# A graph layer's h W2: rows by small products, or W2 as the stationary side and a turn outside TensorE

## The edit

`make_z` now takes W2 as the stationary side and 512 columns of h, which gives z transposed in PSUM (`z_t`). VectorE turns it in squares of 32 x 32 into `squares` after chunk 7, sixteen SBUF transfers (four each beside the loads of chunks 11 to 14) lay its rows in `row_in`, and ScalarE and VectorE split it from there after chunk 15. `squares` and `row_in`, which layer 1 uses in the same way, get places of their own from the start, two of the raw weight buffers lie in `squares`, and the identity is loaded in layer 1.

```diff
-    ROWS_READY_AT = ROWS_AT + RING
+    TURN_Z_AT = ROWS_AT + RING
+    MOVE_Z_AT = 11
+    Z_AT = CHUNKS - 1
...
-        rows = ps("rows", [P, TILES, D])
+        z_t = ps("z_t", [P, HALVES, BLOCK])
...
+            def move_squares(i, landed):
+                for q in range(P // QUAD):
                     at = row_in[q * QUAD:(q + 1) * QUAD].rearrange("r t (f i c) -> r t f i c",
                                                                    f=HALVES, c=QUAD)
                     squared = squares[i * QUAD:(i + 1) * QUAD, :, :, q * QUAD:(q + 1) * QUAD]
-                    sp.dma_start(at[:, :, :, i, :], squared).then_inc(row_landed, 16)
+                    sp.dma_start(at[:, :, :, i, :], squared).then_inc(landed, 16)
+
+            def move_z(b, i):
+                if i == 0:
+                    sp.wait_ge(z_squares_ready, HALVES * (b + 1))
+                    if not isinstance(b, int) or b:
+                        sp.wait_ge(z_lo_ready, b)
+                move_squares(i, z_landed)
...
+                    if of_h is not None and c in range(MOVE_Z_AT, MOVE_Z_AT + P // QUAD):
+                        move_z(of_h, c - MOVE_Z_AT)
...
             def z_high(b):
-                act.wait_ge(feat_used, h_split(b) + 1)
-                nc.scalar.activation(z_hi[:, bass.ds(b * TILES, TILES), :], rows[:],
+                act.wait_ge(z_landed, 16 * MOVES * (b + 1))
+                nc.scalar.activation(z_hi[:, bass.ds(b * TILES, TILES), :], row_in[:],
                                      ACT.Copy).then_inc(z_hi_ready, 1)
...
-                    if of_h is not None and c == ROWS_READY_AT:
+                    if of_h is not None and c == Z_AT:
                         z_high(of_h)
...
+            def turn(half, src):
+                return nc.vector.transpose(squares[:, :, half, :],
+                                           src.rearrange("p (t n) -> p t n", n=P))
+
+            def turn_z(b):
+                for half in range(HALVES):
+                    if half == 0:
+                        dve.wait_ge(z_half_done, b + 1)
+                    else:
+                        dve.wait_ge(feat_used, h_split(b) + 1)
+                    turn(half, z_t[:, half, :]).then_inc(z_squares_ready, 1)
 
             def z_low(b):
                 dve.wait_ge(z_hi_ready, b + 1)
                 at = bass.ds(b * TILES, TILES)
-                low(z_lo[:, at, :], rows[:], z_hi[:, at, :]).then_inc(z_lo_ready, 1)
+                low(z_lo[:, at, :], row_in[:], z_hi[:, at, :]).then_inc(z_lo_ready, 1)
...
-                    if of_h is not None and c == ROWS_READY_AT:
+                    if of_h is not None and c == TURN_Z_AT:
+                        turn_z(of_h)
+                    if of_h is not None and c == Z_AT:
                         z_low(of_h)
...
                 if not isinstance(b, int) or b:
-                    pe.wait_ge(z_lo_ready, b)
-                for j in range(TILES):
-                    n = slice(j * P, (j + 1) * P)
-                    for f in range(HALVES):
-                        last = product(rows[:, j, :], (feat_hi[:, f, n], feat_lo[:, f, n]),
-                                       (w_hi[ROWS_W][:, f, :], w_lo[ROWS_W][:, f, :]),
-                                       f == 0, f == HALVES - 1)
-                last.then_inc(feat_used, 1)
+                    pe.wait_ge(z_squares_ready, HALVES * b)
+                for half in range(HALVES):
+                    last = by_weights(z_t, ROWS_W, half, feat_hi, feat_lo, True, True)
+                    last.then_inc((z_half_done, feat_used)[half], 1)
```

More of the change, by code:

```diff
@@ L72, in graph_resnorm_kernel @@
         last_stats = sb("last_stats", [P, TILES, 2])
-        identity = sb("identity", [P, P])
         stats = sb("stats", [P, TILES, 6])
@@ L86, in graph_resnorm_kernel @@
         chunk_lo = [sb(f"chunk_lo{i}", [P, CK, BLOCK], F32R) for i in range(RING)]
-        w_raw = [sb(f"w_raw{i}", [P, HALVES, D]) for i in range(3)]
+        first_w_raw = sb("first_w_raw", [P, HALVES, D])
+        squares = sb("squares", [P, TILES, HALVES, P])
+        w_raw = [first_w_raw[:]] + [squares[:, i * HALVES:(i + 1) * HALVES].rearrange("p a h n -> p a (h n)")
+                                    for i in range(2)]
         w_hi = [sb(f"w_hi{i}", [P, HALVES, D], F32R) for i in range(3)]
@@ L95, in graph_resnorm_kernel @@
         act_t = sb("act_t", [P, HALVES, BLOCK])
+        row_in = sb("row_in", [P, TILES, D])
         with ExitStack() as start:
@@ L107, in graph_resnorm_kernel @@
         norm = [sb(f"norm{pair}", [P, PAIR, D]) for pair in range(2)]
-        squares = sb("squares", [P, TILES, HALVES, P])
-        row_in = sb("row_in", [P, TILES, D])
+        identity = sb("identity", [P, P])
         acc = ps("acc", [P, HALVES, BLOCK])
         lin = ps("lin", [P, HALVES, BLOCK])
-        rows = ps("rows", [P, TILES, D])
+        z_t = ps("z_t", [P, HALVES, BLOCK])
         back = ps("back", [P, TILES, D])
@@ L154, in graph_resnorm_kernel @@
         tile_norm_ready = [sem(f"tile_norm_ready{j}") for j in range(TILES)]
+        z_half_done = sem("z_half_done")
+        z_squares_ready = sem("z_squares_ready")
+        z_landed = sem("z_landed")
+        ident_landed = sem("ident_landed")
         squares_ready = sem("squares_ready")
@@ L191, in tail_tile @@
         def tail_tile(j):
-            return (back, rows)[j % 2][:, j, :]
+            return back[:, j, :] if j % 2 == 0 else z_t[:, j // PAIR, 0:D]
         block = ctx.enter_context(nc.Block())
@@ L211, in load_weights @@
                     sp.wait_ge(w_lo_ready, 1)
-                sp.dma_start(w_raw[n % 3][:], w[part]).then_inc(w_landed[n], 16)
+                sp.dma_start(w_raw[n % 3], w[part]).then_inc(w_landed[n], 16)
             def load_feats(layer, b, first):
@@ L245, in spread_squares, with move_rows @@
                     squared = squares[i * QUAD:(i + 1) * QUAD, :, :, q * QUAD:(q + 1) * QUAD]
-                    sp.dma_start(at[:, :, :, i, :], squared).then_inc(row_landed, 16)
+                    sp.dma_start(at[:, :, :, i, :], squared).then_inc(landed, 16)
[5 more added lines that the diff above has]
+                move_squares(i, z_landed)
+            def move_rows(b, i):
+                if i == 0:
+                    sp.wait_ge(squares_ready, HALVES * (b + 1))
+                    if isinstance(b, int):
+                        sp.wait_ge(z_lo_ready, BLOCKS)
+                    else:
+                        sp.wait_ge(norm_ready[0], b)
+                        sp.wait_ge(norm_ready[1], b)
+                move_squares(i, row_landed)
             def store_rows(b):
@@ L269, in load_first @@
                         sp.dma_start(bias2[:], b2).then_inc(const_landed, 16)
-                        sp.dma_start(identity[:], ident).then_inc(const_landed, 16)
             def load_block(layer, b, first=False):
+                of_h = behind(layer, b, first)
                 for c in range(CHUNKS):
@@ L283, in load_block @@
                         load_residuals(0)
+                        sp.dma_start(identity[:], ident).then_inc(ident_landed, 16)
                     if c == STORE_AT and layer == 1 and not first:
@@ L286, in load_block @@
                         load_residuals(b)
+                    if of_h is not None and c in range(MOVE_Z_AT, MOVE_Z_AT + P // QUAD):
+                        move_z(of_h, c - MOVE_Z_AT)
                     if c in range(SPREAD_AT, SPREAD_AT + P // QUAD) and layer == 1 and not first:
-                        spread_squares(b - 1, c - SPREAD_AT)
+                        move_rows(b - 1, c - SPREAD_AT)
                     if c == OUT_AT and layer == 1 and not first and not isinstance(b, int):
@@ L343, in weights_high @@
                     act.wait_ge(feat_used, self_split(0, BLOCKS - 1) + 1)
-                nc.scalar.activation(w_hi[W_SLOT[n]][:], w_raw[n % 3][:],
+                nc.scalar.activation(w_hi[W_SLOT[n]][:], w_raw[n % 3],
                                      ACT.Copy).then_inc(w_hi_ready, 1)
@@ L443, in _ @@
             split_first()
-            act.wait_ge(const_landed, 48)
+            act.wait_ge(const_landed, 32)
             split_block(0, 1)
@@ L495, in weights_low @@
                 at = W_SLOT[n]
-                low(w_lo[at][:], w_raw[n % 3][:], w_hi[at][:]).then_inc(w_lo_ready, 1)
+                low(w_lo[at][:], w_raw[n % 3], w_hi[at][:]).then_inc(w_lo_ready, 1)
             def agg_low(b):
@@ L514, in minus_bias @@
             def minus_bias():
-                dve.wait_ge(const_landed, 48)
+                dve.wait_ge(const_landed, 32)
                 nc.vector.tensor_scalar(minus_bias2[:], bias2[:], -1.0, None,
@@ L543, in turn_squares @@
                     dve.wait_ge(resid_ready, HALVES * b + half + 1)
-                    nc.vector.transpose(squares[:, :, half, :], act_t[:, half, :].rearrange(
-                        "p (t n) -> p t n", n=P)).then_inc(squares_ready, 1)
```

(3 more changed lines are left out.)

## What the kernel has to compute

```python
def _graph_conv(feats, adj, W, b):
    agg = adj @ feats                                   # adj is 4096 x 4096
    cat = jnp.concatenate([feats, agg], axis=-1)
    return jax.nn.relu(jnp.einsum('nd,df->nf', cat, W) + b)
h = _graph_conv(x, adj, W1, b1)
out = jax.nn.relu(_graph_conv(h, adj, W2, b2) + h)
return _layernorm(x + out, axis=-1)
```

## Baseline

| | |
|---|---|
| median of the timed runs | 799.97 us |
| the profiled execution, its own time | 799.8 us |
| the profiled execution, span | 798.0 us |
| TensorE clock granted, mean | 0.999 of full speed |
| ScalarE idle before the chunk copies, ended by TensorE | 363.7 us of 399.9 us |
| the products into `rows` in `make_z` | 192 of 128x256, 8 blocks of 24 |
| DMA share and rate from 92 to 138 us (layer 0) | 0.51, 171 GB/s |
| DMA share and rate from 478 to 524 us (layer 1) | 0.76, 236 GB/s |

### Profiler output for the unedited kernel

How to read it: one execution, slowest core, us unless ns; L and a number is a source line. 1 busy time by engine, 2 the same in 40 slices (tenths; PEclk the granted TensorE clock), 3 DMA queues, 4 the chain that set the end, 5 groups by cost and what they waited for, 6 DMA issues and landing times.

```text
span 798.0 us, 10296 instructions
## 1 busy us (share of the span) xinstructions
PE 790.9 (99%) x3591; PEld 658.8 (83%) x3591; DVE 425.1 (53%) x487; ACT 344.4 (43%) x365; POOL 15.4 (2%) x14
## 2 busy tenths in 40 slices
PE   9999999999999999999999999999999999999997
PEld 7888888888888888888888888888888888888886
DVE  6854445445445344444544556545665655556563
ACT  6744444444444344444444344343343434334350
POOL 0000000000000000000000000000000000000000
PEclk9999999999999999999999999999999999999999
DMA  9964655546546455465555648696786868777670
GB/s 334 397 229 164 214 173 171 207 140 227 174 147 231 159 188 175 162 213 174 186 203 197 224 145 276 213 277 226 224 271 175 282 210 276 238 214 263 187 256 32
DMA packets 80161, 168.62 MB, mean 211 GB/s; under 512 B 36240, under 2 KB 37904, under 8 KB 80144
## 3 DMA queue, kind: packets, MB, share of 16 engines
q1 hardware_dynamic: 79568, 167.87, 63.5%
q10 hardware_dynamic: 576, 0.52, 0.2%
HBM read 156.31 MB, written 8.39 MB: 206 GB/s over the span
## 4 chain that ended last, share of the span: by engine, by line
PE 99%; DVE 0%; issue 0%; POOLq 0%; POOL 0%; ACT 0%
PE acc L698 30%; PE acc L699 30%; PE acc L697 30%; PE lin L698 2%; PE lin L697 2%; PE lin L699 2%; PE rows L699 1%; PE rows L698 1%; PE rows L697 1%; PE back L713 0%; PE acc L718 0%; POOLq L59 0%; DVE stats L556 0%; POOL rstd L689 0%; ACT norm L385 0%
## 5 line engine op out<-in xcount | busy, mean ns | idle before, releaser
L465 DVE TENSOR_TENSOR chunk_lo<-raw,chunk_hi 128x1024 fp32r<-128x1024 f32 (+1 forms) x260 | 312.9, 1207 | 298.1 <-ACT chunk_hi L315 296.1
L315 ACT ACTIVATE chunk_hi<-raw 128x1024 fp32r<-128x1024 f32 x252 | 267.8, 1063 | 399.9 <-PE acc L699 363.7
L697 PE MATMUL acc<-chunk_hi,z_hi 128*128 128x512 f32 (+1 forms) x520 | 200.7, 386 | 0.0
L698 PE MATMUL acc<-chunk_lo,z_hi 128*128 128x512 f32 (+1 forms) x520 | 200.6, 386 | 0.0
L699 PE MATMUL acc<-chunk_hi,z_lo 128*128 128x512 f32 (+1 forms) x520 | 200.6, 386 | 0.0
L698 PE MATMUL acc<-chunk_lo,x_hi 128*128 128x512 f32 x510 | 198.5, 389 | 0.0
L697 PE MATMUL acc<-chunk_hi,x_hi 128*128 128x512 f32 x510 | 198.5, 389 | 0.0
L699 PE MATMUL acc<-chunk_hi,x_lo 128*128 128x512 f32 x510 | 198.4, 389 | 0.0
L698 PEld LDWEIGHTS acc<-chunk_lo,z_hi 128*128 128x128 f32 x520 | 97.7, 188 | 19.8
L699 PEld LDWEIGHTS acc<-chunk_hi,z_lo 128*128 128x128 f32 x520 | 97.7, 188 | 19.6
L697 PEld LDWEIGHTS acc<-chunk_hi,z_hi 128*128 128x128 f32 x520 | 97.7, 188 | 19.5
(11 more groups left out here) (75 smaller groups left out, 373.8 us busy)
## 6 DMA issues: line engine op xcount, KB each, us to landing
raw<-adj_t SPq DMA_DIRECT2D x252, 512.0 KB, 3.5
feat_raw<-x_t SPq DMA_DIRECT2D x8, 512.0 KB, 4.3
h_t<-act_t SPq DMA_DIRECT2D x8, 512.0 KB, 3.7
feat_raw<-h_t SPq DMA_DIRECT2D x8, 512.0 KB, 4.7
res_h<-h_t SPq DMA_DIRECT2D x8, 512.0 KB, 4.8
res_x<-x_t SPq DMA_DIRECT2D x8, 512.0 KB, 6.0
row_in<-squares SPq DMA_DIRECT2D x112, 32.0 KB, 3.3
out<-norm SPq DMA_DIRECT2D x14, 256.0 KB, 4.0
```

What stands on the lines that cost most here:

```text
L315: nc.scalar.activation(chunk_hi[c % RING][:], raw[c % RING][:], ACT.Copy).then_inc(hi_ready, 1)
L465: return nc.vector.tensor_tensor(out=out_lo, in0=src, in1=hi.bitcast(F32), op=ALU.subtract)
L697: nc.tensor.matmul(dst, sh, mh, start=start, stop=False, skip_group_check=resumed)
L698: nc.tensor.matmul(dst, sh, ml, start=False, stop=False, skip_group_check=resumed)
```

## Timing with the edit

Run time stayed within half a per cent, down by 0.16%.

The kernel takes 798.41 us (median of 18 runs, 798.07 to 799.56) against 799.87 us of the kernel before in the same runs (799.47 to 800.67). The ratio is 0.9984, with a 95% interval from 0.9978 to 0.9990; the two medians differ by 1.46 us, 0.18%. The profiled execution took 798.34 us, its span is 796.4 us, the mean granted clock 0.999 as before.

What follows compares the result with a forecast made beforehand. TensorE was taken to bound the kernel from end to end; 0.18 us saved in each of 8 blocks, 1.4 us in all, with the added path free, gave 798.6 us, 0.17% less, range 797.8 to 799.9.

Steps and rivals of the forecast that it cites:

- That the time is TensorE's alone: Whole kernel: TensorE bounds it end to end, busy 99% of the span and 99% of the chain that ended last.
- The size of the gain: In `make_z`, 24 narrow products cost 2.90 us, 12 wide ones 2.72: 0.18 us a block, 1.4 us in all.
- That narrow products were the whole reason: In `make_z`, equally many columns are multiplied; only what narrow products lose goes, 0.18 us a block.
- That the added path is free: VectorE's turns and 16 transfers a block run beside TensorE; the last four transfers take 7.8 us of 13.6 available.
- The way to the other side: SyncE queue: load and four issues need 3.0 us against 2.72; TensorE waits 0.5 us a block: 802.5 us; slower: 0.10.

## Afterwards

### Why the prediction was right

The main cause of the gain is the width of the products on TensorE, which sets the time of the kernel from end to end. Per block, 24 products of 256 columns at 0.120 us became 12 of 512 columns at 0.227 us. ScalarE's chunk copies, which TensorE releases, came 5.44 us after each other across these products instead of 5.62, in each of the eight blocks, and 8 times 0.18 us is 1.44 us; measured were 1.46 us, 799.87 to 798.41. TensorE's own lines before the change show the narrow products from 65.83 to 68.70, 2.87 us; the wide ones take 2.72 us (65.65 to 68.37).

```profile
65.83 0.28 PE L697 MATMUL rows<-w_hi,feat_hi 128*128 128x256 f32 x1
65.94 0.28 PE L698 MATMUL rows<-w_lo,feat_hi 128*128 128x256 f32 x1
...
68.70 0.40 PE L697 MATMUL acc<-chunk_hi,x_hi 128*128 128x512 f32 x1
```

- **That the time is TensorE's alone** held. After the change TensorE waits 1.5 us at the start and 0.4 us at the end, and is 99% of the chain that ended last.
- **The size of the gain**, 0.18 us a block and 1.4 us in all, held to 0.1 us, which is nearer than the spread of the runs could promise. It came from two distances between copies on an engine that TensorE releases. Matmul busy times would have misled: 24 x 0.283 = 6.8 us against 12 x 0.389 = 4.7 us would promise 2.1 us a block, because a busy time contains what overlaps with the next product. The Trainium skill (Perfetto Trace Analysis, Identifying the Most-Contended Engine) calls the busy share of matmuls no good measure of how close a kernel is to its roofline, because they are pipelined. The traces here agree that they overlap: the 24 products, busy 6.8 us in sum, took 2.87 us.
- **That narrow products were the whole reason** held. With only the width put back, in two products of 256 columns, and all else of the change kept, the kernel took 799.71 us against 799.81 us of the kernel before. So neither the exchange of the operands nor the later split of z into its high and low parts, after chunk 15 instead of 7, has a share that these runs could show.
- **That the added path is free** held. With the turn and the transfers left out and the wide products kept, the kernel took 798.38 us, against 798.41 with them. The path's 9.1 us of VectorE and 128 transfers of 32 KB lie in time that TensorE does not ask for. The prediction set four issues and the longest landing, 7.8 us, and a queue 2 us late against 13.6 us. These 13.6 us run from copy to copy; from the end of VectorE's split of chunk 10 (79.12) to ScalarE's copy of z (91.36) are 12.2 us. The last transfers had landed by 87.0, more than 4 us early.
- **The way to the other side**, that a load and four issues need more of the queue than a chunk takes and the adjacency loads fall behind, was real in its first half. The loads of chunks 13, 14 and 15 came 2.97, 3.54 and 3.62 us after the ones ahead of them instead of 2.72, so that chunk 15's went out 2.0 us after its buffer was free, and 3.0 us in the last block. But it ended with four chunks, and the ring of four buffers held more: chunk 15's load, issued at 83.83, had landed at 87.7 and was wanted at 90.39. No load made TensorE wait.

What the prediction left open was why a narrow product loses. A product of 512 columns takes 0.227 us and one of 256 columns 0.120 us; the 256 columns between them cost 0.107 us, 0.417 ns a column, and so each carries some 13 ns that are not columns. On TensorE twelve products fewer are 0.15 us of the 0.18 a block, 2.87 to 2.72; the rest follows: the next ten distances between aggregation products come to 2.29 us behind the narrow products and 2.27 behind the wide ones. These 13 ns, taken as a cost fixed for each product, let me expect 802 us for four products of 128 columns. The kernel took 819.82 us: the products stood 0.112 us apart, not 0.066. With 64 stationary columns in place of 128 in five of six products they stood 0.060 us apart at 128 columns and 0.113 at 256, 7 ns above their columns instead of 13. So both the floor and the smaller loss go with the stationary columns, and the number of products is only how often it is paid. The floor follows the pace of the loads of the stationary columns: at 128 columns a load began 0.11 us after a whole one and 0.06 us after a half one, and two whole products stood 0.05 to 0.06 us apart where the first one's load had begun while the wide product ahead of it ran. The Trainium skill (TensorE: Matmul & The Clock Gate, LDWEIGHTS) puts a load of the stationary operand at its columns over 1.2, 107 ns for 128; the floor of 112 ns agrees within 5 ns. Its start-to-start of columns over 2.4 plus 2.5 ns (same page, Back-to-back issue gap, for one product alone) does not hold for these float32r pairs of load and product: 13 ns were measured. Whether the 13 ns are load time that is not hidden or come with the output rows, which the runs with 64 stationary columns halved too, stays open.

### What to carry to other kernels

When TensorE sets the time, count its products and read the distance of their starts: the same multiplications in fewer, wider products gain only what each product pays beside its columns, here 13 ns at 128 stationary columns, and much more below the floor of 0.112 us, which 256 columns just clear. Here that was worth 1.46 us of 800. The operand with the long free side belongs on the moving side even where the result then comes out transposed, if other engines have the time to turn it. Price the turn by the slack of the buffers, not by the queue's pace over a few chunks: a queue that fell behind by 0.3 to 0.9 us with each of three chunks, 2.0 us in sum and 3.0 in the last block, cost nothing because a ring of four loads covered it.

### What the runs showed of the hardware that was not expected

- Halving the columns from 256 to 128 saves a float32r product with 128 stationary columns only 0.120 - 0.112 = 0.008 us. With 64 stationary columns it saves 0.113 - 0.060 = 0.053 us.
- The start of the kernel varies by itself. ScalarE's copy ahead of the first `make_z`, before any product that the change touches, starts between 65.70 and 66.11 us in the six traces of the changed kernel and its variants, and at 66.09 before the change. The changed kernel's 65.91 lies in that spread, so the 0.18 us between it and 66.09 need not be the change's; they are part of the difference of the two spans, 798.0 - 796.4 = 1.6 us. The medians of 18 runs differ by 1.46 us.
